# Reordering the triangle matmuls of a delta-rule attention stage, with a second buffer for the top level

### What does this kernel compute?

```python
k = _l2norm(k)
k_ = -beta[..., None] * k
gk = _interleave(log_f, zero)
a  = _interleave(k_ * jnp.exp(log_f), k_)
bb = _interleave(k, k)
kk, vv, qq = _interleave(zero, k), _interleave(zero, v), _interleave(zero, q)

def step(S, inp):
    g, a_t, b_t, k_t, v_t, q_t = inp
    bS = jnp.einsum('bhk,bhkv->bhv', b_t, S)
    S = jnp.exp(g)[..., None] * S + a_t[..., None] * bS[:, :, None, :] + k_t[..., None] * v_t[:, :, None, :]
    o = jnp.einsum('bhk,bhkv->bhv', q_t, S)
    return (S, o)
```

### What was edited?

- `left_top` and `right_top` get a second buffer each, by parity of the pair of chains; VectorE's wait for the top tiles goes back one pair.
- TensorE, for each chain: first the tiles of levels 1 and 2, then (second chain of a pair) the first half of the top level, then the head sum, then the second half of the top level. Before, the head sum came first and both top halves last. The hardware loop over pairs is written out.
- ScalarE copies results out in that same order. The priming increments of three semaphores go, and the counts waited for go down with them.
- The last `regroup` leaves the block of the triangles and is issued by SyncE in the block of `invert`.

```diff
-            left_top, right_top = tb("left_top", [P, UN, 2, LW]), tb("right_top", [P, UN, 2, RW])
+            left_top = [tb(f"left_top{i}", [P, UN, 2, LW]) for i in range(2)]
+            right_top = [tb(f"right_top{i}", [P, UN, 2, RW]) for i in range(2)]
...
-                    return left_top[:, :, n % 2, :], right_top[:, :, n % 2, :]
+                    return left_top[n // 2 % 2][:, :, n % 2, :], right_top[n // 2 % 2][:, :, n % 2, :]
...
-                            if l == 0 and n >= 2:
-                                dve.wait_ge(s_At, 2 * (n // 2))
+                            if l == 0 and n >= 4:
+                                dve.wait_ge(s_At, 2 * (n // 2) - 2)
...
                     def evac(n):
                         b, c = n % 2, chain(n)
-                        act.wait_ge(s_ts, n + 1)
-                        if n >= 2:
-                            act.wait_ge(s_tst[b], 16 * 4 * (n // 2))
-                        act.copy(fsum[b][:, :], p_f[:, 0:UN // 4 * FE]).then_inc(s_tse, 1)
                         for half in range(2):
                             act.wait_ge(s_A, 2 * n + half + 1)
                             act.copy(a_sb[:, c * UN + half * UN // 2:c * UN + (half + 1) * UN // 2, :].rearrange("p u x -> p (u x)"),
                                      A[half][:, 0:UN // 2 * PAIR * RW]).then_inc(s_Ae, 1)
                         if b == 1:
                             top(n, 0)
+                        act.wait_ge(s_ts, n + 1)
+                        if n >= 2:
+                            act.wait_ge(s_tst[b], 16 * 4 * (n // 2))
+                        act.copy(fsum[b][:, :], p_f[:, 0:UN // 4 * FE]).then_inc(s_tse, 1)
+                        if b == 1:
                             top(n, 1)
 
-                    act.sem_inc(s_tse, 1)
-                    act.sem_inc(s_Ae, 2)
-                    act.sem_inc(s_Ate, 1)
...
-                    def one(j, b):
-                        n = 2 * j + b
+                    def top(n, half):
+                        j = n // 2
+                        if 2 * j + half >= 1:
+                            pe.wait_ge(s_Ate, 2 * j + half)
+                        pe.sem_inc(s_go, 1)
+                        tiles(A_top, UN // 2 * half, left_top[j % 2], right_top[j % 2]).then_inc(s_At, 1)
+
+                    for n in range(CHAINS):
+                        b = n % 2
+                        pe.wait_ge(s_low, n + 1)
+                        for half in range(2):
+                            if n >= 1:
+                                pe.wait_ge(s_Ae, 2 * n - 1 + half)
+                            pe.sem_inc(s_go, 1)
+                            tiles(A[half], UN // 2 * half, left[b], right[b]).then_inc(s_A, 1)
+                        if b == 1:
+                            pe.wait_ge(s_key, n + 1)
+                            top(n, 0)
                         pe.wait_ge(s_pr, n + 1)
-                        pe.wait_ge(s_tse, n + 1)
+                        if n >= 1:
+                            pe.wait_ge(s_tse, n)
                         for x in range(4):
                             t = pe.matmul(p_f[x * HD:(x + 1) * HD, 0:UN // 4 * FE], headcol[:, :],
                                           prod[b][:, x * UN // 4 * FE:(x + 1) * UN // 4 * FE], start=True, stop=True)
                         t.then_inc(s_ts, 1)
-                        pe.wait_ge(s_low, n + 1)
-                        for half in range(2):
-                            pe.wait_ge(s_Ae, 2 * n + half + 1)
-                            pe.sem_inc(s_go, 1)
-                            tiles(A[half], UN // 2 * half, left[b], right[b]).then_inc(s_A, 1)
-
-                    with pe.Fori(0, CHAINS // 2) as j:
-                        for b in range(2):
-                            one(j, b)
-                        pe.wait_ge(s_key, 2 * j + 2)
-                        for half in range(2):
-                            pe.wait_ge(s_Ate, 2 * j + half + 1)
-                            pe.sem_inc(s_go, 1)
-                            tiles(A_top, UN // 2 * half, left_top, right_top).then_inc(s_At, 1)
+                        if b == 1:
+                            top(n, 1)
...
-                        sp.wait_ge(s_tse, n + 2)
+                        sp.wait_ge(s_tse, n + 1)
...
-                    regroup(sp, CHAINS - 1)
-
-        invert(nc, outer, sb, sem, psum, s, env, a_sb, a_top, tk, s_tk)
+
+        invert(nc, outer, sb, sem, psum, s, env, a_sb, a_top, tk, s_tk, regroup)
...
     with nc.Block() as block:
+
+        @block.sync
+        def _(sp):
+            regroup(sp, CHAINS - 1)
```

More of the change, by code:

```diff
@@ L1835, in _, with invert @@
                                          fsum[n % 2][x * HD:x * HD + HQ, :]).then_inc(s_tst[n % 2], 16)
-                    regroup(sp, CHAINS - 1)
-        invert(nc, outer, sb, sem, psum, s, env, a_sb, a_top, tk, s_tk)
+        invert(nc, outer, sb, sem, psum, s, env, a_sb, a_top, tk, s_tk, regroup)
 def pass_rows(t, n, b, first=0):
     return t[bass.ds(first + b * SEQ + n * PT, PT), :].rearrange("(i p) d -> p i d", p=P)
-def invert(nc, scope, sb, sem, psum, s, env, a_sb, a_top, tk, s_tk):
+def invert(nc, scope, sb, sem, psum, s, env, a_sb, a_top, tk, s_tk, regroup):
     ident, ta, mask, xT, fg, wv, wrank, v, gt = (env[n] for n in "ident ta mask xT fg wv wrank v gt".split())
```

### What did one profiled run look like?

One profiled execution on the slowest core, in us unless ns is written; L12 is line 12 of the kernel. 1 busy time (PEld: TensorE's weight loads), 2 busy tenths in 40 slices (PEclk: granted clock), 3 DMA queues, 4 the chain that ended last, 5 costly groups with the idle time before them and its releaser, 6 DMA issues. The chain is left out here.

```text
span 1977.2 us, 68627 instructions
## 1 busy us (share of the span) xinstructions
PE 1518.4 (77%) x26124; PEld 1277.3 (65%) x26125; DVE 1169.9 (59%) x3492; ACT 779.3 (39%) x1805; POOL 754.3 (38%) x976
## 2 busy tenths in 40 slices
PE   5499999997657478664776647786557799999995
PEld 5499999996235365353653526544455699999994
DVE  7546444443288775778766796757967346444442
ACT  1243333332456234573335643356523243333331
POOL 2455322222075241572513825218334023522221
PEclk9999999999778587786887967877768899999998
DMA  9554322222101000010000001000100563332224
GB/s 305 181 155 94 66 48 47 48 48 35 53 6 47 22 21 22 5 40 31 22 22 2 22 30 38 21 6 8 45 12 11 187 188 54 85 69 48 47 48 112
DMA packets 84242, 116.31 MB, mean 59 GB/s; under 512 B 12952, under 2 KB 74464, under 8 KB 82016
## 3 DMA queue, kind: packets, MB, share of 16 engines
q1 hardware_dynamic: 56224, 76.27, 12.3%
q0 software_dynamic: 27360, 37.80, 10.6%
q10 hardware_dynamic: 544, 0.86, 0.1%
HBM read 64.87 MB, written 54.21 MB: 60 GB/s over the span
## 5 line engine op out<-in xcount | busy, mean ns | idle before, releaser
L1057 POOL DMA_INDIRECT x<-ffn_yout,ffn_place x142 | 222.9, 1570 | 530.9 <-DVE ffn_yout L989 459.1
L995 DVE TENSOR_TENSOR ffn_inner<-ffn_inner,ffn_bank 128x512 f32<-128x512 f32 x142 | 97.6, 687 | 352.0 <-PE ffn_bank L869 349.6
L869 PE MATMUL ffn_bank<-ffn_tileT,ffn_gate_now 128*128 128x128 f32 x2272 | 279.6, 277 | 0.0
L869 PE MATMUL ffn_bank<-ffn_tileT,ffn_up_now 128*128 128x128 f32 x2272 | 277.6, 275 | 0.0
L879 PE MATMUL ffn_bank<-ffn_w,ffn_inner 128*128 x1136 | 268.9, 380 | 1.7 <-DVE ffn_yout L989 1.7
L869 PEld LDWEIGHTS ffn_bank<-ffn_tileT,ffn_gate_now 128*128 128x128 f32 x2272 | 267.8, 194 | 0.1
L869 PEld LDWEIGHTS ffn_bank<-ffn_tileT,ffn_up_now 128*128 128x128 f32 x2272 | 265.9, 192 | 0.0
L950 ACT ACTIVATE ffn_inner<-ffn_bank 128x512 f32<-128x512 f32 x142 | 84.8, 597 | 458.4 <-PE ffn_bank L869 458.4
L879 PEld LDWEIGHTS ffn_bank<-ffn_w,ffn_inner 128*128 128x128 f32 x1136 | 205.0, 190 | 24.4 <-issue 2.5
L812 ACT COPY ffn_gate_now<-ffn_w 128x1024 f32 x142 | 148.4, 1045 | 29.6 <-issue 21.9
L812 DVE COPY ffn_up_now<-ffn_w 128x1024 f32 x142 | 99.2, 699 | 53.3 <-issue 42.2
(11 more groups left out here) (498 smaller groups left out, 3119.5 us busy)
## 6 DMA issues: line engine op xcount, KB each, us to landing
ffn_w<-in_w1t_dram SPq DMA_DIRECT2D x16, 1024.0 KB, 5.5
ffn_tile<-xs SPq DMA_DIRECT2D x122, 130.0 KB, 2.0
ffn_w<-in_w2t_dram SPq DMA_DIRECT2D x16, 512.0 KB, 6.6
ffn_x<-in_x_dram SPq DMA_DIRECT2D x16, 256.0 KB, 5.2
x<-ffn_x SPq DMA_DIRECT2D x16, 256.0 KB, 6.0
pass_xa<-x SPq DMA_DIRECT2D x12, 256.0 KB, 3.3
pass_xr<-x SPq DMA_DIRECT2D x12, 256.0 KB, 2.6
x<-pass_xr SPq DMA_DIRECT2D x12, 256.0 KB, 2.3
```

Of the source, the lines that this page charges most:

```text
L869: t = pe.matmul(bank[:, i * P:(i + 1) * P], half_now[half][b][:, k, i * P:(i + 1) * P], rowsT[b][:, k * P:(k + 1) * P], start=(k == 0), st ...
L995: dve.tensor_tensor(inner[b][:, :], inner[b][:, :], p_u[b][:, :], ALU.mult).then_inc(s_act, 1)
L1057: pool.indirect_dma_start(total, bass.IndirectOffsetOnAxis(ap=place[b][:, 0:1], axis=0), yout[b][:, :], None, compute_op=ALU.add).then_inc ...
```

### How long did it take before?

| what | value |
|---|---|
| median of 3 runs | 1984.41 us (1979.1 to 1989.38) |
| the profiled execution, its own time | 1979.1 us |
| its span in the trace | 1977.2 us |
| busy: PE / PEld / DVE / ACT / POOL | 77% / 65% / 59% / 39% / 38% |
| mean granted TensorE clock | 0.870 of full speed |
| triangle tiles (L1799), first and last start in the loop | 561.8 to 1126.8 us |
| the same in the last pass | 1339.9 to 1385.7 us |
| head sums (L1809) in the loop, waiting for POOL `pass_prod` | 112.1 us in 25 waits |

### What was predicted before the run?

VectorE together with ScalarE was taken to bound the changed stage. A later head sum in the looped passes, +2.5 us, less 1.6 us in the last pass, gave about +1 us: 1984 us, within 1976 to 1992.

### Faster or slower?

Run time went up by 1.1%.

The changed kernel took 2011.39 us (median of 5 runs, 2004.0 to 2016.23) where the kernel before took 1989.38 us in the 5 runs timed beside it: ratio 1.0112, 95% interval 1.0073 to 1.0151. It is slower by about 1.1%.

The account below looks back on a forecast made before the run.

Parts of the forecast that it names:

- What bounds the stage: Changed stage of each pass, about 45 us: VectorE and ScalarE set the period; matmuls off that path except top-buffer waits.
- the 5.7 us of VectorE's waits: VectorE waiting for the top-level buffer, whole run: a second pair of buffers removes nearly all of it.
- TensorE's instruction supply: TensorE's written-out program in the changed stage: late fetching named only as a risk, with no term in the total.
- strongest way to the other side: Unrolled TensorE program fetched late, 1 us or more for each of 32 chains, about 2015 us; slower had chance 0.07.
- the sum: Whole change: +2.5 us in the looped passes less 1.6 us in the last, about +1 us.
- the head sum behind the top tiles: End of each looped pass: inversion starts about 1.0 us later despite the saved wait; three passes lose 1.5 to 3 us.
- a gain of 1.6 us in the last pass: End of the last pass: 2.7 us come off the keys, and the inversion starts 1.6 us earlier.
- The moved regroup: Final regroup issued in the next block: with shorter TensorE and ScalarE tails, may give back 1 or 2 us.

### Why was the prediction wrong?

**What bounds the stage: right for its middle.** The prediction had VectorE and ScalarE set the period of a chain, and TensorE off their path except at the single top buffer. The second buffer did take all of the 5.7 us of VectorE's waits away. That this shortens the run was not seen: alone, with a loop body of two pairs, it made no measurable difference (1983.92 us against 1985.64 us, ratio 0.9998), and from the start of the first key product to the end of the last the four passes together took 174.3 us before, 176.1 us there and 176.6 us in the changed kernel. Both kernels also had gaps in TensorE's instructions, so the gain of the buffer without them was not measured.

**The step that failed: TensorE's instruction supply was taken as free.** The prediction named the late arrival of the written-out TensorE program as its strongest way to the other side, at about 2015 us, but gave a slower kernel a chance of 0.07 and left the cost out of the sum; that is the way the time went, 2011.39 us. The main cause of the slowdown is the writing out of TensorE's loop. With that edit alone, on the kernel before, the kernel took 2012.66 us against 1985.64 us (ratio 1.0128, interval 1.0072 to 1.0185), as much as the whole change (1.0112). In the loop the instructions of two chains are fetched once and used four times. Written out, each stage has 3 more bodies of 400 matmuls with 400 weight loads, 2400 instructions, in each of 4 passes; the instruction queue moved 0.64 MB more in 39 packets, 93 against 54, which is 67 bytes for each instruction. TensorE uses them faster than they arrive: two gaps in a row came 3.8 and 3.9 us apart with 126 and 127 matmuls between them, and 127 tiles with their weight loads take 1.66 us at full clock. So TensorE stopped inside runs of equal tiles every 126 or 127 matmuls or a multiple of that, 23 gaps and 43.4 us in all against 0.9 us before, the longest 2.7 us. With a hardware loop whose body of two pairs runs twice, the queue moved 68 packets, the gaps (17.7 us in 14) stood in the first turn, but for two of 0.4 us where the second begins, and the changed kernel fell to 1997.61 us.

The Trainium skill states the same unit: its page "Runtime: NRT & Kernel Launch", section "Instruction fetch mechanics", has instruction memory refilled in blocks of 16 KiB, 256 instructions. By that the trace agrees, with 16.4 KB a packet and 127 pairs from gap to gap. The same section calls the cost of crossing a block mostly hidden and says kernels prefer full unrolling where possible; here the measurement decides otherwise, for tiles this small: two gaps in a row came 3.8 and 3.9 us apart, where 127 tiles at full clock take 1.66 us.

**Why it hurt at the end of a stage.** The gaps are 8.8 to 12.6 us a pass, and the stage grew by 7.6 to 9.0 us. Ahead of the last key product they cost little: of the 32.3 us that the four stages grew, 30.1 us are in the tails and only 2.2 us ahead of them. That fits gaps falling into time in which TensorE would have waited for VectorE anyway, which no run shows by itself. After the last key product nothing hides them: the tail, from the start of the last key product to the inversion, grew from 5.1 to 11.8 us in the third pass. Just before it TensorE had a gap of 1.14 us and a head sum of 1.51 us at the lower clock instead of 0.85 us, so the last chain's low tiles (levels 1 and 2) started 1.0 us after the last key product began, where before they started 0.1 us ahead of it. Another 2.67 us is one gap within the first half of the top tiles, right ahead of the last head sum. With the old order, one top buffer and the loop written out, part of the gaps came back as VectorE waiting (18.6 us for the top tiles against 5.7) and the tails grew from 20.8 to 33.7 us in sum; with the new order and two buffers VectorE did not wait for the top tiles, and the tails grew to 50.9 us. The time was the same, 2012.66 and 2011.39 us.

**The other step, mis-sized: the head sum behind the top tiles.** The prediction put the last head sum one run of top tiles, 0.9 us, behind the last key product, and the loss at 1 us a looped pass, with a gain of 1.6 us in the last pass. It took the low tiles for finished by then. With the new order alone, in the loop, they only began 0.6 us ahead of the end of the last key product, because they too wait for that chain's factors. At a granted clock of 1.00 (2.4 GHz), in the first and last pass, low tiles and top tiles took 1.65 and 0.85 us and the head sum came 1.65 us behind. In the second and third pass the clock over these tiles was 0.56, mostly the lower of its two levels (1.2 GHz); they took 2.7 and 1.4 us, and the head sum came 3.15 us behind. TensorE had idled 1.84 us just ahead of the low tiles in the first pass and 1.80 and 1.84 us in the second and third, so this wait alone does not decide which clock it gets. The tails grew by 2.3 and 1.8 us where the clock was 1.00 and by 3.9 us where it was lower, 11.8 us in sum. The four stages took 14.4 us more and the kernel 0.39% more (1994.40 us, interval 0.10% to 0.67%), where the sum said about 1 us for the whole change. In that order the head sum no longer uses the time in which TensorE waits for the factors; it is put behind them, and the two transfers that the inversion waits for start later.

**The moved regroup: no gain seen.** Issuing the last transfer in the next block was to give back 1 or 2 us. In all kernels with the new order the inversion waited for that transfer itself (1.9 to 2.0 us at the end of the third pass, where it was 0.06 us before), since it started later. From the start of the last head sum to the inversion the third pass took 5.5 us with the new order and 5.9 us before, so a few tenths may have come back. It was not tried by itself.

**What stays open.** How the stages' growth adds up: order alone 14.4 us, written out alone 25.6 us, all together 32.3 us, so they overlap. In medians against the same 25 runs of before it is 8.8, 27.0 and 25.8 us: on top of the new order, writing out and the second buffer cost 17.0 us; on top of the written-out loop, the order and the buffer cost nothing measurable. The granted clock of the third stage was 0.87 before and 0.77 after, but also 0.78 with the order alone, almost without gaps, and 0.73 with the second buffer alone, where that stage took only 1.2 us more. Where a lower clock met the tail it cost 1.5 us a pass in the kernel with the order alone; what it cost in the changed kernel was not separated from the gaps.

### What carries over to other kernels?

Before writing out a hardware loop on TensorE, count its instructions against the time that the stage leaves: with these 32x32 tiles the engine used up 16.4 KB of instructions in 1.66 us, and the next 16.4 KB came after 3.8 to 3.9 us; a loop body of 800 or 1600 instructions was not fetched again in its next turn. Read the "issue" rows: idle time inside a run of equal instructions, with gaps at equal counts, pointed here to instruction supply, and the instruction queue's packets (54 to 93) and the run with nothing but the loop written out confirmed it. And work that is ready early (here the head sum, ready 0.8 us ahead of the last factors and needed by the longest chain behind) belongs in front of work that still waits.

### What did the runs show of the hardware?

- Straight TensorE code of small tiles gets about 127 matmul and weight-load pairs every 3.8 to 3.9 us once it has run dry (two gaps in a row in the second pass): 16.4 KB in 3.85 us, an estimate of 4.3 GB/s. At full speed it takes 127 of them in 1.66 us, which would need 9.9 GB/s by the same estimate.
- A loop body of 2 x 800 = 1600 such instructions was not fetched again in its second turn: 68 packets, against 93 written out and 54 with a body of 800.
- The granted clock differed between passes with the same work: after waits of 1.84, 1.80, 1.84 and 1.71 us in the four passes of the kernel with the order alone, the 128 low tiles took 1.65 us at a clock of 1.00 in the first and last pass, and 2.7 us in the second and third, where it was 0.56 over the low tiles and the first top tiles.
